# Top-2 stage: four slots gathered ahead, routing reordered, second product in plain fp32

**Profile.** The page is one execution under the profiler, slowest core; times in us unless marked ns, Lnnn a source line. Parts: engine busy times, 40 slices in busy tenths (PEclk is TensorE's granted clock), DMA queues, the critical chain, the costliest instruction groups (busy, mean ns, idle before and its releaser), DMA issues. The chain is left out here.

```text
span 985.0 us, 16517 instructions
## 1 busy us (share of the span) xinstructions
PE 827.5 (84%) x5143; PEld 711.1 (72%) x5143; DVE 746.0 (76%) x1575; ACT 534.6 (54%) x1076; POOL 394.9 (40%) x432
## 2 busy tenths in 40 slices
PE   3998999997679899988989899999737779777976
PEld 2776788886567778777767777776527779777975
DVE  5774988888979988989879888887655667545753
ACT  2114222231368776777667777777425557545752
POOL 3001222223545544555445544550103654557444
PEclk9898999997889999999999999999957899878979
DMA  5000111101000100000001000000162664657552
GB/s 204 1 1 33 32 48 48 48 33 43 1 1 23 43 1 1 15 13 40 2 1 35 0 0 1 1 1 1 41 249 66 192 208 135 205 136 210 143 165 28
DMA packets 24347, 60.31 MB, mean 61 GB/s; under 512 B 3344, under 2 KB 11792, under 8 KB 23760
## 3 DMA queue, kind: packets, MB, share of 16 engines
q1 hardware_dynamic: 18224, 50.51, 14.8%
q0 software_dynamic: 5760, 7.87, 5.2%
q10 hardware_dynamic: 288, 1.05, 0.3%
HBM read 53.39 MB, written 6.03 MB: 60 GB/s over the span
## 5 line engine op out<-in xcount | busy, mean ns | idle before, releaser
L1031 ACT ACTIVATE PT_hi<-bank 128x384 fp32r<-128x384 f32 (+1 forms) x128 | 70.3, 549 | 82.8 <-PE bank L1140 82.7
L1024 ACT ACTIVATE probs<-probs,exp_rtotal 128x384 f32<-128x384 f32 (+1 forms) x128 | 85.9, 671 | 27.5 <-DVE exp_rtotal L1316 25.5
L1298 DVE TENSOR_REDUCE negmax<-bank 128x1 f32<-128x384 f32 (+1 forms) x128 | 78.8, 616 | 26.2 <-PE bank L1131 23.2
L1580 POOL DMA_INDIRECT out_x<-d_y_rows,d_scatter_index x30 | 52.4, 1746 | 105.4 <-DVE d_y_rows L1766 100.8
L1017 ACT ACTIVATE probs<-bank,exp_bias,r 128x384 f32<-128x384 f32 (+1 forms) x128 | 92.4, 722 | 3.9 <-issue 2.2
L1309 DVE TENSOR_TENSOR PT_lo<-bank,PT_hi 128x384 fp32r<-128x384 f32 (+1 forms) x128 | 78.9, 617 | 17.1 <-ACT PT_hi L1031 14.5
L946 POOL TENSOR_TENSOR r<-means,c_minus_half 128x6 f32<-128x6 f32 x32 | 46.0, 1436 | 102.1 <-DVE means L1260 102.1
L1746 DVE TENSOR_TENSOR d_w_lo<-d_w_raw,d_w_hi 128x1024 fp32r<-128x1024 f32 x60 | 74.1, 1237 | 16.1 <-ACT d_w_hi L1611 15.4
L1140 PE MATMUL bank<-ident,probs 128*128 128x128 f32 x448 | 72.5, 279 | 12.5 <-ACT probs L1024 12.1
L937 POOL TENSOR_TENSOR squares<-q_rows 128x512 f32<-128x512 f32 x32 | 34.2, 1069 | 100.1 <-ACT kv_rows L987 98.9
L88 PE MATMUL bank<-d_hT_of_slot_hi,d_w_lo 128*128 128x256 f32 x240 | 72.8, 303 | 1.5 <-DVE d_hT_of_slot_lo L1756 1.5
(11 more groups left out here) (254 smaller groups left out, 2928.6 us busy)
## 6 DMA issues: line engine op xcount, KB each, us to landing
d_w_raw<-in_wd SPq DMA_DIRECT2D x60, 512.0 KB, 5.9
b_w_raw<-in_wb SPq DMA_DIRECT2D x17, 384.0 KB, 3.0
c_w_raw<-in_wqkv SPq DMA_DIRECT2D x4, 1024.0 KB, 4.9
c_wo_raw<-in_wo SPq DMA_DIRECT2D x4, 512.0 KB, 4.1
d_b_b<-in_wd SPq DMA_DIRECT2D x15, 132.0 KB, 2.1
ctxT_raw<-in_ctxT ACTq DMA_DIRECT2D x2, 512.0 KB, 6.8
x<-in_x SPq DMA_DIRECT2D x2, 512.0 KB, 6.9
h_rows<-h SPq DMA_DIRECT2D x2, 512.0 KB, 3.0
```

The lines of the kernel that those rows point to most:

```text
L1024: act.activation(probs[:, slot, 0:keys], probs[:, slot, 0:keys], ACT.Copy, scale=rtotal[:, slot:slot + 1]).then_inc(s["probs_ready"], 1)
L1031: act.activation(PT[0][:, n // 4, 0:kt, n // 2 % 2, j * P:j * P + P], banks[2 + j][:, 0:kt * P].rearrange("p (k n) -> p k n", k=kt), ACT.C ...
L1298: v.tensor_reduce(negmax[:, slot:slot + 1], banks[slot][:, 0:keys], AX_X, ALU.max, negate=True).then_inc(s["negmax_done"], 1)
L1580: p.indirect_dma_start(out=out, in_=y[:, i % 2, t, :], in_offset=None, compute_op=ALU.add, out_offset=bass.IndirectOffsetOnAxis(ap=scatter ...
```

**Timings so far.**

| | us |
|---|---|
| median of three runs (lowest, highest) | 983.34 (979.13, 986.8) |
| the profiled execution, its own time | 986.78 |
| its span, first to last instruction | 985.0 |
| PE, PEld busy in the span | 827.5, 711.1 |
| DVE, ACT, POOL busy in the span | 746.0, 534.6, 394.9 |
| mean granted TensorE clock, share of full speed | 0.925 |

**Computes.**

```python
x = inputs.reshape(-1, inputs.shape[-1])
gate_probs = jax.nn.softmax(x @ gate_w + gate_b, axis=-1)
weights, selected = jax.lax.top_k(gate_probs, K)            # K = 2 of E = 8
weights = weights / jnp.sum(weights, axis=-1, keepdims=True)
comb = jnp.zeros((n, E), x.dtype).at[jnp.arange(n)[:, None], selected].set(weights)
h = jax.nn.gelu(jnp.einsum('nd,edf->enf', x, w1) + b1[:, None, :])
expert_out = jnp.einsum('enf,efd->end', h, w2) + b2[:, None, :]
out = jnp.einsum('ne,end->nd', comb, expert_out)
```

**Change tried.** Rows are gathered for four slots ahead instead of two. The second product becomes one plain fp32 matmul of the GELU's output with the loaded weights, so the split of the activations and of half of each weight piece is gone; a loaded piece is then held until that product is done. b2 no longer goes through GpSimd: it is multiplied with the matrix of weights by token and expert and added to x ahead of the slots. b1 and b2 are loaded ahead of the stage. The routing forms the row numbers first and the row weights behind them; ScalarE copies the logits before it splits weights; the first four weight pieces are issued ahead of the store of h; and the moments of the last norm are computed in pairs of tiles. The diff, cut to its core:

```diff
         def _(sp):
+            def piece(q, one):
+                if q >= RING:
+                    sp.wait_ge(s["down_done"], q - RING + 1)
+                j = q % PAIRS
+                sp.dma_start(raw[:, q % RING], one[:, j * PIECE:(j + 1) * PIECE]).then_inc(raw_loaded[q % RING], 16)
+
+            for q in range(PAIRS):
+                piece(q, dram["wd"][0])
             start.store_h(sp, norm, 1)
+            for q in range(PAIRS, 3 * PAIRS):
+                piece(q, dram["wd"][q // PAIRS])
+            sp.wait_ge(s["b2_added"], 4)
             sp.dma_start(out[0:B * S].rearrange("(t p) d -> p t d", p=P), x[:]).then_inc(s["out_set"], 16)
...
+            for q in range(3 * PAIRS, ED * PAIRS):
+                piece(q, dram["wd"][q // PAIRS])
+            sp.wait_ge(s["slots_ready"], 1)
+            experts = [sp.value_load(slot_expert[0:1, i:i + 1], min_val=0, max_val=ED - 1) for i in range(SLOTS - ED)]
+            for i, expert in enumerate(experts):
+                sp.dma_start(b1_over[:, i], dram["b1"][bass.ds(expert, 1)].rearrange("a p c -> (a p) c"))\
+                    .then_inc(s["b1_over_loaded"], 16)
+            for q in range(ED * PAIRS, UNITS):
+                piece(q, dram["wd"][bass.ds(experts[q // PAIRS - ED], 1)].rearrange("a p n -> (a p) n"))
             sp.wait_ge(s["scattered"], 32 * SLOTS)
...
             def gather(i):
 
-                if i >= 2:
-                    p.wait_ge(s["turned"], i - 1)
+                if i >= AHEAD:
+                    p.wait_ge(s["turned"], i - AHEAD + 1)
                 for t in range(2):
                     p.indirect_dma_start(
-                        out=rows[:, i % 2, t, :], out_offset=None, in_=start.h_rows,
+                        out=rows[:, i % AHEAD, t, :], out_offset=None, in_=start.h_rows,
                         in_offset=bass.IndirectOffsetOnAxis(ap=gather_index[:, 2 * i + t:2 * i + t + 1], axis=0),
-                    ).then_inc(gathered[i % 2], 16)
...
+                    ).then_inc(gathered[i % AHEAD], 16)
...
             def scatter(i):
...
-            p.wait_ge(s["weight_ready"], 1)
+            for i in range(AHEAD):
+                gather(i)
             p.wait_ge(s["scatter_ready"], 1)
             p.wait_ge(s["out_set"], 16)
             for i in range(SLOTS):
-                weigh_b2(i)
-                if i + 2 < SLOTS:
-                    gather(i + 2)
+                if i + AHEAD < SLOTS:
+                    gather(i + AHEAD)
                 scatter(i)
...
         def w_hi(eng, q):
 
             eng.wait_ge(raw_loaded[q % RING], 16 * (q // RING + 1))
             if q >= RING:
-                eng.wait_ge(s["down_done"], q - RING + 1)
+                eng.wait_ge(s["up_done"], q - RING + 1)
                 eng.wait_ge(s["w_lo"], q - RING + 1)
             eng.wait_ge(s["w_hi"], q)
...
             def split_w(q):
                 w_hi(act, q)
-                act.activation(w[0][:, q % RING], raw[:, q % RING], ACT.Copy).then_inc(s["w_hi"], 1)
+                act.activation(w[0][:, q % RING], raw[:, q % RING, 0:2 * D], ACT.Copy).then_inc(s["w_hi"], 1)
...
             def unit(q):
                 i, j, ring = q // PAIRS, q % PAIRS, q % 3
-                if j == 0:
-                    act.wait_ge(extra_loaded[i % 2], 16 * (i // 2 + 1))
+                if q == ED * PAIRS:
+                    act.wait_ge(s["b1_over_loaded"], 16 * (SLOTS - ED))
+                b1 = start.b1[:, i] if i < ED else b1_over[:, i - ED]
                 for c in range(2):
                     act.wait_ge(s["up_done"], q + 1)
                     if q >= 3:
-                        act.wait_ge(s["aT_lo"], q - 2)
+                        act.wait_ge(s["down_done"], q - 2)
                     act.activation(g[:, ring, c, :], banks[q % 4][:, c * 2 * P:(c + 1) * 2 * P],
                                    ACT.Gelu_apprx_tanh,
-                                   bias=extra[:, i % 2, 2 * j + c:2 * j + c + 1]).then_inc(s["gelu_ready"], 1)
-                act.wait_ge(s["gelu_ready"], 2 * q + 2)
-                if q >= 3:
-                    act.wait_ge(s["down_done"], q - 2)
-                act.activation(aT[0][:, ring], g[:, ring], ACT.Copy).then_inc(s["aT_hi"], 1)
+                                   bias=b1[:, 2 * j + c:2 * j + c + 1]).then_inc(s["gelu_ready"], 1)
...
+            def copy_logitsT(half):
+                act.wait_ge(s["route_matmuls"], routed[f"logitsT_half{half}"])
+                act.activation(logitsT[:, half], banks[4 + half][0:ED, :], ACT.Copy).then_inc(s["logitsT_copied"], 1)
+
+            copy_logitsT(0)
             norm.scalar_hi(act, 1)
+            copy_logitsT(1)
+            act.wait_ge(s["gap_ready"], 2)
+            act.activation(second[:], gap[:], ACT.Exp).then_inc(s["second_ready"], 1)
+            act.wait_ge(s["route_matmuls"], routed["counts"])
+            act.activation(counts16[:], banks[7][:, 0:P], ACT.Copy).then_inc(s["counts_copied"], 1)
+            act.activation(warm[:], ident[:, 0:1], ACT.Gelu_apprx_tanh)
             split_w(0)
             split_w(1)
+            act.wait_ge(s["route_matmuls"], routed["combineT"])
             for half in range(2):
-                act.wait_ge(s["logitsT_done"], half + 1)
-                act.activation(logitsT[:, half], banks[4 + half][0:ED, :], ACT.Copy).then_inc(s["logitsT_copied"], 1)
-            act.wait_ge(s["gap_ready"], 1)
-            act.activation(second[:], gap[:], ACT.Exp).then_inc(s["second_ready"], 1)
-            act.wait_ge(s["counts_done"], 1)
-            act.activation(counts16[:], banks[7][:, 0:P], ACT.Copy).then_inc(s["counts_copied"], 1)
+                act.activation(logitsT[:, half], banks[6 + half][0:ED, :], ACT.Copy).then_inc(s["combineT_copied"], 1)
             split_w(2)
             split_w(3)
...
             def down(q):
                 i, j = q // PAIRS, q % PAIRS
-                pe.wait_ge(s["aT_lo"], q + 1)
-                if j == 0 and i >= 2:
-                    pe.wait_ge(s["y_ready"], 2 * (i - 1))
+                pe.wait_ge(s["gelu_ready"], 2 * q + 2)
+                if j == 0:
+                    pe.wait_ge(s["y_ready"], 2 * (i - 1)) if i >= 2 else pe.wait_ge(s["b2_added"], 3 + i)
                 for c in range(2):
                     for t in range(2):
                         at = 2 * D + c * D
-                        ins = product(pe, Y[i % 2][:, t * D:(t + 1) * D],
-                                      both(aT, ALL, q % 3, c, slice(t * P, (t + 1) * P)),
-                                      both(w, ALL, q % RING, slice(at, at + D)),
-                                      j == 0 and c == 0 and t == 0, j == PAIRS - 1 and c == 1, shared=True)
+                        ins = pe.matmul(Y[i % 2][:, t * D:(t + 1) * D], g[:, q % 3, c, t * P:(t + 1) * P],
+                                        raw[:, q % RING, at:at + D], start=j == 0 and c == 0 and t == 0,
+                                        stop=j == PAIRS - 1 and c == 1, skip_group_check=True)
                 ins.then_inc(s["down_done"], 1)
...
+            turn_logits(1)
...
+                      skip_group_check=True).then_inc(s["route_matmuls"], 1)
             for u in range(PICKS):
                 if u % (PICKS // 2) == 0:
                     pe.wait_ge(s["placed"], 2 * u // PICKS + 1)
-                ins = pe.matmul(banks[1][:, 0:3 * ROWS], row_hit[:, u, :],
-                                tile_values[:, u].rearrange("p v r -> p (v r)"),
+                ins = pe.matmul(banks[1][:, 0:ROWS], row_hit[:, u, :], tile_token[:, u],
                                 start=u == 0, stop=u == PICKS - 1)
-            ins.then_inc(s["rowmap_done"], 1)
+            ins.then_inc(s["route_matmuls"], 1)
+            pe.wait_ge(s["combine_ready"], 1)
+            for t in range(TILES):
+                ins = pe.transpose(banks[6 + t // HT][0:ED, t % HT * P:t % HT * P + P], combine[:, t, :], ident[:])
+            ins.then_inc(s["route_matmuls"], 1)
+            pe.wait_ge(s["placed"], 3)
+            for u in range(PICKS):
+                ins = pe.matmul(banks[0][:, 0:2 * ROWS], row_hit[:, u, :],
+                                tile_weight[:, u].rearrange("p v r -> p (v r)"),
+                                start=u == 0, stop=u == PICKS - 1)
+            ins.then_inc(s["route_matmuls"], 1)
+            for t in range(TILES):
+                pe.wait_ge(s["combineT_copied"], t // HT + 1)
+                ins = pe.matmul(banks[2 + t // 2][:, t % 2 * D:t % 2 * D + D],
+                                logitsT[:, t // HT, t % HT * P:t % HT * P + P], start.b2[:],
+                                start=t % 2 == 0, stop=t % 2 == 1, skip_group_check=True)
+                if t % 2:
+                    ins.then_inc(s["route_matmuls"], 1)
...
             def w_lo(q):
                 v.wait_ge(s["w_hi"], q + 1)
-                v.tensor_tensor(w[1][:, q % RING], raw[:, q % RING], f32(w[0][:, q % RING]),
```

(193 more changed lines are left out.)

51 lines of the change are left out of this document (8 added, 43 removed).

**Predicted.** The prediction took TensorE, waiting for gathers before, to bind the slots afterwards. 30 us saved over 15 slots and 5 us ahead of them sum to 35: 983 - 35 = 948 us, between 925 and 985.

**Outcome.** New time over old: 0.965, so faster.

| | before | after |
|---|---|---|
| median of four runs, us (lowest, highest) | 981.83 (979.13, 986.8) | 948.47 (944.2, 951.08) |
| after to before, 95% interval | | 0.965 (0.9596 to 0.9705) |
| profiled execution: its time, span, us | 986.78, 985.0 | 951.08, 949.2 |
| last attention matmul to the first slot's transposes, us | 38.2 | 33.5 |
| first slot's transposes to the last matmul, us (15 slots) | 230.9 | 200.5 |

33 us were saved on the medians. In the two traces 30.4 lie inside the slots and 4.8 ahead of them.

The account below looks back on a forecast made before the run.

Parts of the forecast that it names:

- the lead takes it off the path: Top-2 slots: the gather's 7.4 us of DMA stand on the chain of waits; four buffers take it off.
- a late gather costs its DMA time, some 7 us: Top-2 slots: the gather, issued behind a scatter that waits for the slot's result, puts 7.4 us of DMA on the chain.
- TensorE binds afterwards and a slot takes 14.0 us: Top-2 slots: 48 fp32r matmuls 5.8 us, transposes 0.5, 16 plain fp32 matmuls 7.7; together 14.0 us, with TensorE binding.
- The plain matmul was put at four fp32r ones, 0.48 us: Second product in the slots: one plain fp32 matmul estimated at four times an fp32r one, 0.48 us, 7.7 us a slot.
- this saves 30 us over 15 slots: Top-2 slots: 14.0 us against a mean of 16.0 before saves 2 us a slot, 30 us over 15.
- the 16.0 of the two stretches: Top-2 slots before the change: mean slot time of 16.0 us, taken from two profiled stretches.
- neither ScalarE nor VectorE binds once they lose splits: Top-2 slots: ScalarE and VectorE lose the splits for the second product, so neither should bind; no size given.
- 5 us ahead of the slots, as 8 saved and 3 spent: Ahead of the slots: logits copy and narrower row map save about 8 us; b2's products and second row map leave 5.
- The other side, a plain matmul at 0.7 us with its weight loads exposed: Second product: 0.7 us a matmul, slot 17.5 us, kernel about 1,001 us; chance 0.15 for slower by over 1%.

**Why the prediction was right, and which of its terms were off.**

The forecast was 948 us, and the kernel took 948.47. The mechanism was right; that the numbers meet so closely is luck, as the terms below show. The main cause of the gain is that TensorE no longer waits for gathered rows. Before, it did so in every second slot, 39.4 us in six waits, with 2.1 us more behind the one that was read, at a lower granted clock. With the gathers put four slots ahead and nothing else changed, the old kernel fell from 984.21 to 933.25 us, 51 us. The plain fp32 product gives part of that back: the changed kernel with the second product put back to three fp32r matmuls took 930.39 us, 18 less than with it.

- That TensorE waits for the gather, and that the lead takes it off the path: right, and shown by the lead alone. Credit to the four buffers only was too narrow. GpSimd's multiplication by b2, which the prediction named in passing and did not price, stood in front of the gather. Moving the gather ahead of it in the old kernel, one swap, gave 981.15 to 946.92 us, about as much as the whole change. There are two cures for one wait, and their gains don't add up: four buffers instead of two saved 51 us in the old kernel, and 8 us (938.77 to 930.39) where b2 was off GpSimd and the second product was the split one.
- That a late gather costs its DMA time, some 7 us: right as a row, but that time was probably in part an effect of the queue. The multiplication released 2 MB of weight loads together with the gather; with the swap no gather took more than 6.2 us, where the late ones had taken 6.6 to 8.9. The collision itself was not tried alone.
- That TensorE binds afterwards and a slot takes 14.0 us: right in kind; a full slot takes 13.0. The plain matmul was put at four fp32r ones, 0.48 us, and takes 0.43, which is 0.8 us a slot; the rest is the fp32r pitch, 0.118 us and not 0.12, and the transposes. The Trainium skill, "FP8 and Floating Point Precision", section TensorE Precision Notes, says that true fp32 makes four passes through the array. The measured 0.43 us is 3.7 times the 0.118 us of an fp32r matmul, near to four; the passes themselves show in no row.
- That this saves 30 us over 15 slots: 30.4 in the trace, but from two misses that cancel. The mean slot before was 15.4 us (230.9 / 15) and not the 16.0 of the two stretches it was read from, and the mean slot after was 13.4 (200.5 / 15) and not 14.0. It is above the 13.0 of a full slot since TensorE starts the first slot at a granted clock of 0.50, which lasts past 746 us, and waits 1.6 us in it for VectorE's split.
- That neither ScalarE nor VectorE binds once they lose splits: right, but the splits did not have to go. With them put back, TensorE was still full, at 11.8 us a slot.
- 5 us ahead of the slots, as 8 saved and 3 spent: the total is 4.8 in the two traces (38.2 to 33.5), and again two misses cancel. Between the row map that the gathers need and the first slot's transposes, TensorE now works 12.5 us (the weights' transposes, the second row map, b2's products), not 3 more. Some 17 us are saved: the map is done 11 us sooner after attention, and the 6.3 us wait for the first gather, which now runs beside that work, is gone. No run takes these parts one by one.
- The other side, a plain matmul at 0.7 us with its weight loads exposed: it did not come. In a full slot of 13.0 us TensorE's matmuls leave no idle time.

**What to carry to other kernels.**

When an engine waits again and again for a transfer, add up what stands on the queue in front of the late transfer, from the event that releases it, and compare that with one turn of the engine: here 17.4 us against 11.6. If the first is longer, the wait comes back, here in every second turn. Look first for work in that queue that can stand behind the transfer, before spending buffers. A change that does two things is worth taking apart: here one part gave 51 us by itself in the old kernel, and another took 18 back.

**What the runs showed of the hardware that was not expected.**

- A plain fp32 matmul of 128 x 128 by 256 columns shows as two records and takes 0.43 us at full clock; three fp32r ones of the same size take 0.35 (0.118 each). The plain one saves the splits and costs TensorE a fifth more.
- In the routing TensorE has little to do for a while, 0.59 us of work in 7.0, and its granted clock falls to 0.50, the 1.2 GHz level. It stays there through the next 16 us, in which TensorE is shown busy all of the time, and into the first slot. The b2 products of the changed kernel, eight matmuls in 16 records, so take 7.1 us ahead of the first slot's transposes. The Trainium skill, "TensorE: Matmul & The Clock Gate", section What's actually happening, gives 1.2 and 2.4 GHz as the two levels; the rows agree, with 0.50 here and 1.00 in full slots. Routing in the changed kernel, start:end, us, then busy time of each engine and the granted clock; behind them the b2 products:

```profile
716.00:723.00 7.00, 0.59 (x4) 0.26 (x4) 6.37 (x22) 2.91 (x5) 0.00 (x0) 0.57 0.69 281
723.00:727.00 4.00, 4.00 (x19) 3.75 (x20) 1.84 (x6) 0.00 (x0) 0.00 (x0) 0.50 0.00 0
727.00:732.00 5.00, 5.00 (x23) 4.22 (x22) 2.49 (x5) 2.22 (x4) 3.49 (x3) 0.50 0.20 56
732.00:739.00 7.00, 7.00 (x17) 4.96 (x18) 2.33 (x5) 0.00 (x0) 4.75 (x5) 0.50 0.35 102
```

```profile
731.78 7.19 PE L1773 MATMUL bank<-d_b,gate_logitsT 8*128 8x256 f32 x16
```
